# Own rows of x chosen by ScalarE and GpSimd in the mixture, and a share product with its contraction padded from 49 to 128 rows

**Profile.** The page is one execution under the profiler, slowest core; times in us unless marked ns, Lnnn a source line. Parts: engine busy times, 40 slices in busy tenths (PEclk is TensorE's granted clock), DMA queues, the critical chain, the costliest instruction groups (busy, mean ns, idle before and its releaser), DMA issues. The chain is left out here.

```text
span 371.7 us, 7277 instructions; the slowest of 8 cores (366.5 to 371.7 us)
## 1 busy us (share of the span) xinstructions
PE 315.0 (85%) x2735; PEld 208.4 (56%) x2735; DVE 296.0 (80%) x642; ACT 212.0 (57%) x368; POOL 192.0 (52%) x116
## 2 busy tenths in 40 slices
PE   5835489898699888999887999698899969999994
PEld 1421125455245445556355788486687757777883
DVE  5497966999989956887869789999997963889854
ACT  4463384595547567654447768466688733554321
POOL 7336456487539547551517654346567850767000
PEclk9995558999689999999989999899999989999998
DMA  7666660000000302110131313112224322441000
GB/s 199 199 170 209 175 236 2 2 4 0 2 1 8 106 28 89 61 58 0 30 122 58 115 57 115 58 57 90 90 93 157 100 90 90 142 160 60 2 2 28
DMA packets 15919, 30.36 MB, mean 82 GB/s; under 512 B 2137, under 2 KB 11227, under 8 KB 15884
## 3 DMA queue, kind: packets, MB, share of 16 engines
q1 hardware_dynamic: 15884, 29.89, 25.9%
HBM read 28.02 MB, written 1.84 MB: 80 GB/s over the span
## 5 line engine op out<-in xcount | busy, mean ns | idle before, releaser
L86 PE MATMUL bank<-s_xT,b_wffn 128*128 128x512 f16 x192 | 51.5, 411 | 4.8 <-DVE b_g L990 4.8
L539 POOL TENSOR_TENSOR b_pT<-b_ex,b_pT 128x1280 f16<-128x1280 f32 x16 | 43.2, 2701 | 15.0 <-ACT b_pT L389 15.0
L1253 POOL TENSOR_TENSOR a_pn<-a_ex,a_pn 128x768 f16<-128x768 f32 x16 | 26.4, 1651 | 45.9 <-DVE a_pn L1536 45.9
L1135 POOL TENSOR_TENSOR s_w<-s_stage_pieces,s_w 128x1600 f16<-128x1600 f32 (+2 forms) x13 | 39.4, 3033 | 16.9 <-ACT s_w L1126 16.5
L802 ACT ACTIVATE b_ex<-bank 128x512 f32<-128x512 f32 (+1 forms) x48 | 21.8, 526 | 30.7 <-PE bank L599 28.5
L377 POOL TENSOR_TENSOR b_hT<-b_gp,b_hT 128x512 f16<-128x512 f32 x15 | 21.2, 1411 | 31.0 <-ACT b_hT L808 31.0
L86 PE MATMUL bank<-s_xo,s_w 128*128 128x256 f16 x300 | 35.2, 273 | 0.0
L86 PEld LDWEIGHTS bank<-s_xT,b_wffn 128*128 128x128 f16 x192 | 17.9, 103 | 25.9 <-DVE b_g L990 5.7
L86 PEld LDWEIGHTS bank<-s_xo,s_w 128*128 128x128 f16 x300 | 29.2, 98 | 3.8 <-issue 0.4
L891 DVE CUSTOM_DVE_ANT_0 b_masked<-bank,b_causal 128x512 bf16<-128x512 f32 (+1 forms) x64 | 27.2, 484 | 3.0 <-PE bank L569 3.0
L86 PE MATMUL bank<-b_wdown,b_hT 128*128 128x256 f16 x192 | 24.1, 276 | 3.8 <-POOL b_hT L377 3.5
(11 more groups left out here) (228 smaller groups left out, 763.8 us busy)
## 6 DMA issues: line engine op xcount, KB each, us to landing
s_stage_pieces<-in_w SPq DMA_DIRECT2D x8, 800.0 KB, 4.4
fp_codes<-in_codes SPq DMA_DIRECT2D x6, 512.0 KB, 8.2
fp_scales<-in_scales SPq DMA_DIRECT2D x6, 512.0 KB, 9.3
s_stage_pieces<-in_w SPq DMA_DIRECT2D x4, 768.0 KB, 4.8
b_stage<-in_wqk SPq DMA_DIRECT2D x4, 512.0 KB, 4.2
s_stage_pieces<-in_wo SPq DMA_DIRECT2D x4, 512.0 KB, 3.5
s_stage_pieces<-in_wqk SPq DMA_DIRECT2D x4, 512.0 KB, 3.3
qk_stacks<-b_raw SPq DMA_DIRECT2D x12, 128.0 KB
```

Source lines behind the costliest of these rows:

```text
L86: mm = pe.matmul(out, lhs[c][a], rhs[c][b], start=start and c == 0 and i == 0, stop=stop and c == n - 1 and i == 2, skip_group_check=True)
L539: pool.tensor_tensor(pT[:, h % 2, 1, :], ex[:, h % 2, :], pT[:, h % 2, 0, :], ALU.subtract).then_inc(p_lo, 1)
L1135: eng.tensor_tensor(lo, full, hi, ALU.subtract).then_inc(self.lo_done, 1)
L1253: pool.tensor_tensor(pn[:, n % 2, 1, :], ex[:, n % 2, :], pn[:, n % 2, 0, :], ALU.subtract).then_inc(pn_lo, 1)
```

**Timings so far.**

| what | value |
|---|---|
| time, median of 3 runs | 375.62 us (374.11 to 375.9) |
| the profiled execution: its time, its span | 373.47 us, 371.7 us |
| spans of the eight cores | 366.5 to 371.7 us |
| TensorE, VectorE, ScalarE, GpSimd busy | 85%, 80%, 57%, 52% |
| TensorE busy, 290 to 300 us, and its granted clock | 8.87 of 10 us, 1.00 |
| granted clock, 302.7 to 306.6 us | 0.61 |
| TensorE busy, 340 to 360 us, and its granted clock | 20.00 of 20 us, 1.00 |
| ScalarE, one tanh of 128x512 float32 (L1719) | 0.60 us |
| `sel` loaded (L1271) | issued at 184.2 us, 306.2 KB |

**Computes.**

```python
xn = _layernorm(x)
s  = _L1_attn_ref(xn, ...)        # 16 heads of 128, causal, then w_o and b_o
cw = zeros((T, E)).at[..., idx].add(w)     # shares of the 16 experts, 4 of them not zero
h  = silu(einsum('td,edh->teh', xf, w1)) * einsum('td,edh->teh', xf, w3)
y  = einsum('teh,ehd,te->td', h, w2, cw)
z  = silu(xf @ sw1) * (xf @ sw3) @ sw2     # the shared expert
x  = x + s * silu(y + z)
```

**Change tried.**

`x_own` is no longer made in `attention1`. In `mixture` ScalarE, in its step 9, multiplies the even and the odd rows of x by this core's two flags, into `x_own` and a new buffer `x_other`; GpSimd adds the two after its last weight piece, and both residuals wait for that sum. `sel` and `share` get 128 partitions in place of 49. The rows of `sel` that are new are zeros, and those of `share` are the ones that its memset wrote. The load of `sel` grows with them.

```diff
-        self.sel = sb("sel", [SHARE_ROWS, HID1], F16)
-        self.share = sb("share", [SHARE_ROWS, OWN], F16)
+        self.sel = sb("sel", [P, HID1], F16)
+        self.share = sb("share", [P, OWN], F16)
...
-                def choose_own_x():
-                    x4 = x.rearrange("p (j s) d -> p j s d", s=SHARERS)
-                    do(dve.tensor_scalar(x_own[:, :, :], x4[:, :, 0, :], mine[:, 0:1], None, ALU.mult))
-                    dve.scalar_tensor_tensor(out=x_own[:, :, :], in0=x4[:, :, 1, :], scalar=mine[:, 1:2],
-                                             in1=x_own[:, :, :], op0=ALU.mult, op1=ALU.add).then_inc(own_done, 1)
...
-                    if n == SHARE_STEP + 2:
-                        choose_own_x()
...
+        x_other = sb("x_other", [P, NO, D], F32)
+        x_scaled, x_chosen = sem("x_scaled"), sem("x_chosen")
+        OWN_STEP = 9
...
         def residual(eng, j):
             eng.wait_ge(e_g, j + 1)
+            eng.wait_ge(x_chosen, 1)
...
                     for i in pieces_at(n):
                         pieces.high(act, i)
+                    if n == OWN_STEP:
+                        x4 = x.rearrange("p (j s) d -> p j s d", s=SHARERS)
+                        for k, part in enumerate((x_own, x_other)):
+                            act.activation(part[:, :, :], x4[:, :, k, :], ACT.Copy, scale=mine[:, k:k + 1]).then_inc(x_scaled, 1)
...
                 for i in range(pieces.early, len(pieces.order)):
                     pieces.low(pool, i)
+                pool.wait_ge(x_scaled, 2)
+                pool.tensor_tensor(x_own[:, :, :], x_own[:, :, :], x_other[:, :, :], ALU.add).then_inc(x_chosen, 1)
                 residual(pool, 0)
...
-    sel = np.zeros((SHARE_ROWS, HID1), np.float16)
+    sel = np.zeros((P, HID1), np.float16)
```

More of the change, by code:

```diff
@@ L222, in network @@
         pieces = Pieces(nc, ctx, A, wqk, wv, wo, experts)
-        attention1(nc, A, x, xT, xo, x_own, mine, ident, ident_b, zeros, wqk, wv, wo, bqkv, experts, pieces, psum)
-        mixture(nc, A, xT, xo, x_own, zeros, experts, pieces, stored, psum)
+        attention1(nc, A, xT, xo, mine, ident, ident_b, zeros, wqk, wv, wo, bqkv, experts, pieces, psum)
+        mixture(nc, A, x, xT, xo, x_own, mine, zeros, experts, pieces, stored, psum)
 STAGE = 1024
@@ L1151, in expert_hidden, with attention1 @@
     return mm
-def attention1(nc, A, x, xT, xo, x_own, mine, ident, ident_b, zeros, wqk, wv, wo, bqkv, experts, pieces, psum):
+def attention1(nc, A, xT, xo, mine, ident, ident_b, zeros, wqk, wv, wo, bqkv, experts, pieces, psum):
     SC = HD1 ** -0.5
@@ L1634, in _, with mixture @@
                         low(n + 1, 2)
-def mixture(nc, A, xT, xo, x_own, zeros, experts, pieces, stored, psum):
+def mixture(nc, A, x, xT, xo, x_own, mine, zeros, experts, pieces, stored, psum):
     w2, sel, share = experts.w2, experts.sel, experts.share
```

**Forecast.** The prediction took a loop in which TensorE, VectorE and GpSimd take turns as the bound around the removed code. It summed 3.6 us from attention and 0.6 us from padding, 4.2 off 375.6: 371.4 us, range 369.6 to 373.7.

**Effect.** New time over old: 0.9876, so faster.

| | before | after |
|---|---|---|
| median time | 374.87 us (373.27 to 375.9, 4 runs) | 369.77 us (368.41 to 372.43, 4 runs) |
| ratio, 95% interval | | 0.9876 (0.9837 to 0.9916) |
| spans of the eight cores, profiled execution | 366.5 to 371.7 us | 361.7 to 368.3 us |
| from the last turn but one to the start of the mixture | 18.81 us in seven cores, 17.17 in one | 15.20 us in all eight |
| start of the mixture to the end, mean of eight cores | 58.27 us | 57.58 us |

By the ratio the kernel is 4.65 us faster (1.24% of 374.87), with an interval of 3.1 to 6.1 us; the medians lie 5.10 us apart. The chip has a slower state with lower granted clocks, and executions in it are left out of every ratio, and of the time of the third experiment, where they were four of ten.

A forecast was written before the change was run, and what follows sets the result against it.

The forecast's parts named there:

- 3.6 were forecast: End of attention: TensorE's wait shrinks from 2.96 to about 1 us and its clock stays up, 2.0 + 1.6 us.
- Not all of the freed time arrives: Attention, VectorE: of 3.96 us freed, part is lost as the scaling waits for GpSimd; last result near 299.0, not 301.0.
- The clock: TensorE behind its wait in attention: a wait of about 1 us should leave the clock up, worth 1.6 us.
- The term that was off: the padding: Mixture: a pair of products costs 0.22 us padded to 128 rows, not 0.32; six pairs on the chain give 0.6 us.
- What was forecast to cost nothing: Mixture: two ScalarE operations of about 0.6 us and a GpSimd sum of about 1 us fall into gaps.
- The larger load of the selection matrix: Load of the selection matrix, at 184 us: it grows, but is far from its reader.
- The way to the other side: Attention and mixture: scaling collides fully, clock falls, ScalarE's new work delays products 2 to 3 us: 376.5 us; slower: 0.03.

The follow-up runs named there:

- the third experiment: Against the kernel before, the chooser's first operation on VectorE written as scalar_tensor_tensor with a buffer of zeros, in place of tensor_scalar: 376.27 us, ratio 1.0054.

**Why the prediction was right in its sum and off in one term.**

Forecast were 371.4 us, 4.2 us less than the 375.6 then known of the kernel before, and most likely faster. Measured were 369.77 us against 374.87, and a ratio of 0.9876 (0.9837 to 0.9916), which makes 4.65 us less. Below, "the stretch" is the time from the transposes of the last head but one (12 products of TensorE, L1316) to the start of the mixture; TensorE's long wait for the last head's probabilities lies in it.

**The main cause.** VectorE's choosing of the own rows of x, in the step before the last probabilities, started just after GpSimd began a 3.11 us subtraction, and its first operation took 3.21 us. It did so because it could not run beside GpSimd: with only that subtraction put a step later, the same operation in the same place took 0.48 us, TensorE's wait behind it fell from 2.96 to 0.24 us, and the stretch fell from 18.81 to 14.45 us. The change took the chooser out of that place, and the stretch fell to 15.20 us in all eight cores. The move alone, with the selection matrix left at 49 rows, gave a ratio of 0.9913 (0.9883 to 0.9943), 3.3 us, where 3.6 were forecast. The Trainium skill, page "SBUF — State Buffer", section "SBUF: two separate sides", says that VectorE and GpSimd share a port pair as an exclusive lock, taken by a VectorE operation in a 2-port performance mode or with two SBUF inputs; the traces agree, 3.21 and 0.48 us with and without GpSimd.

**Not all of the freed time arrives.** The forecast said that the scaling of the probabilities would be held up in the chooser's place, so that 3.96 us less of VectorE's work would shorten TensorE's wait only to about 1 us. It took 1.83 instead of 0.49 us, and the wait is 0.98 us. The same 0.98 us appeared when the chooser stayed on VectorE but ran in the last step (ratio 0.9919, 0.9885 to 0.9953): there it took 0.48 and 0.75 us in a gap and added nothing to the stretch. So the engine did not matter, the place did.

**The clock.** The forecast priced a fall of TensorE's clock behind the 2.96 us wait at 1.6 us and said that a wait of 1 us would not bring it. The price is 1.64 us (18.81 against 17.17 us between cores of the kernel before). In the 32 cores in which this wait was 0.24 to 0.99 us (the changed kernel, the move alone, the chooser in the last step, and GpSimd's subtraction a step later) the clock behind it stayed at 1.00 in each. What the forecast left out is that the fall is not sure: it came in seven of eight cores before, but in one of eight with only the padding added, at the same 2.96 us; and in five of eight when work was put in to make the wait 2.55 us. Since the slowest core sets the time, a fall counts in full only where it hits a late core. The slowest core had it in the kernel before and in the one with the added work, and with the padding alone it fell to a core 1.7 us ahead of the slowest. The Trainium skill, page "TensorE: Matmul & The Clock Gate", section "What's actually happening", says that the chip's watch on the engine's activity runs free of the kernel, so that the moment of a change differs from run to run; the split between cores with equal waits agrees, and no run here tests its cause.

**The term that was off: the padding.** The forecast said that a pair of 49-row products costs 0.32 us and a padded one 0.22, so 0.1 us for each of six pairs on the chain, 0.6 us. A step of the mixture (36 products of 128 rows and one pair) in fact became 0.21 us shorter, from 4.36 to 4.15: besides the pair itself, the 36 products of 128 rows took 0.10 us less. The forecast had counted their 4.04 us as their own. Beside them the weight loader had stood idle for 0.21 us on either side of the 49-row loads, and no longer does; that this is the reason is likely and not shown. The chain of the kernel before has five whole pairs and a single product behind its last wait, so some 5 x 0.21 + 0.1 = 1.15 us should have come, but the whole mixture became only 0.69 us shorter (58.27 to 57.58, means of eight cores).

What took the rest back are TensorE's waits, and in them stands the same collision as in attention. In the first half of the mixture TensorE waits for low parts of the hidden values. VectorE makes them by a subtraction from SBUF to SBUF that takes 1.4 to 3.1 us beside GpSimd's weight pieces and 0.69 us once these are done, in every core of every kernel here. Each of TensorE's waits ends with such a subtraction. The faster TensorE only waits longer, 3.1 us in place of 1.7 in all (means). No run takes this collision away, so what it costs in the end is not shown. It takes 24.88 us to the end of the third of these waits, where it had taken 24.77, and only from there to the end is it faster, 32.70 in place of 33.50 us. A further wait, of up to 0.65 us, came in two cores. So the term came out near 0.6 by two errors that cancel, which is luck. It also depends on the pair of profiles compared. Of the eight kernels the five with 49 rows have means of 58.27 to 58.84 us in the mixture, the three with 128 rows 57.58, 57.60 and 58.29: with the chooser moved the padding is worth 1.2 us there, and with the chooser in place nothing that stands out of the scatter. With the padding alone the time was 0.9975 of before (0.9941 to 1.0008), so the times don't prove its share of the gain; that a step is 0.21 us shorter is shown, with and without the move.

**What was forecast to cost nothing did.** ScalarE's operations took 0.71 us each (forecast 0.6) and GpSimd's sum 1.27 us (forecast 1), and it was ready 14 us ahead of its reader. The larger load of the selection matrix is issued at the start of attention; from its issue to the last turn but one took 110.5 us before (core 2) and 109.8 us after (core 5). The way to the other side, priced at 376.5 us without a sum, needed the scaling held up as long as the chooser (it was 1.83 us, not 3.21), the clock down all the same (it was up in all eight cores), and new work that delays the mixture's products; none of the three came.

**What stays open.** 3.6 us in the stretch and 0.7 us in the mixture make 4.3; the difference to 4.65 is within the interval. Open are also why the clock falls in one core and not in another behind the same wait, and why the mixture of 49-row kernels differs by up to 0.6 us in its means.

**What to carry to other kernels.**

When an elementwise operation on VectorE takes many times what its columns cost, look at what GpSimd does at that moment before you count it as VectorE's work; the cure is to change the place of either of the two, and the engine is secondary. Moving GpSimd's subtraction by a step won more of the stretch here (14.45 us) than moving the chooser (15.20), though the times do not tell the two apart. Then ask what slides into the emptied place: the scaling of the probabilities inherited 1.3 us of the wait, and that set what was won. Look also at both sides of an odd-shaped product for what it costs its neighbours: here half of its price stood in their rows. And a faster step is worth something only behind the last wait for another engine: ahead of it, what TensorE saved went into longer waits.

**What was not expected of the hardware.**

- VectorE's operations with two SBUF inputs are held up by GpSimd just as the one with a single input: a scalar_tensor_tensor of 128x512 took 3.47 us beside a GpSimd subtraction and 0.75 us after it, ending 0.54 us behind GpSimd's, where the tensor_scalar ended 0.28 us behind. A copy out of PSUM was not held up (0.69 us), nor a reciprocal of 128x2 from SBUF to SBUF (0.15 us at 296.95, amid the subtraction). Nor was a scalar_tensor_tensor with one of its inputs in PSUM: `m_gt<-m_gb,bank` of 128x512 took 0.67 us at 319.31 in the kernel before (core 2), amid a subtraction of GpSimd from 319.01 to 322.47.
- The weight loads of 49 rows last as long as those of 128 (92 to 96 ns against 95 to 98), and the two of a pair lie over one another (0.11 us for both, against 0.21), but the loader stood idle for 0.21 us on changing to them and 0.21 us on changing back. The Trainium skill, page "TensorE: Matmul & The Clock Gate", section "LDWEIGHTS (loading the stationary operand)", says that the time of a load depends on its columns and not its rows; for the load itself the trace agrees, and the idle time stands beside it.
- Waits of 2.55 to 3.22 us brought TensorE's clock down in 20 of 32 cores (7, 1, 7 and 5 of 8 in four kernels, equal within each), and waits of 0.24 to 0.99 us in none of 32. In the mixture a wait of 1.75 us did in one core and one of 2.35 us in another, while waits of 1.78 to 1.95 us did not in four.
